# Rows of the input set apart in DRAM by a gap, in a grouped convolution block on eight cores

**Profiler page.** The page is one execution under the profiler, slowest core; times in us unless marked ns, Lnnn a source line. Parts: engine busy times, 40 slices in busy tenths (PEclk is TensorE's granted clock), DMA queues, the critical chain, the costliest instruction groups (busy, mean ns, idle before and its releaser), DMA issues.

```text
span 155.8 us, 1731 instructions; the slowest of 8 cores (154.9 to 155.8 us)
## 1 busy us (share of the span) xinstructions
PE 129.1 (83%) x528; PEld 54.2 (35%) x528; DVE 132.0 (85%) x172; ACT 127.0 (82%) x172; POOL 8.0 (5%) x30
## 2 busy tenths in 40 slices
PE   6261867999999999999999998999995959999700
PEld 2010332333434434334434433434352525553200
DVE  0067989999999999999999999999999999993500
ACT  3024188999999999999999999999998995999400
POOL 4058100000000000000000000000000000000000
PEclk9999999999999999999999999999999995999965
DMA  3999999999999999999999999999999999799895
GB/s 83 255 321 319 312 322 348 348 349 332 331 327 348 341 338 333 345 335 338 340 371 417 342 349 348 353 345 339 350 351 345 359 337 353 275 404 356 321 362 213
DMA packets 7353, 51.61 MB, mean 331 GB/s; under 512 B 816, under 2 KB 944, under 8 KB 5552
## 3 DMA queue, kind: packets, MB, share of 16 engines
q1 hardware_dynamic: 7200, 51.38, 95.3%
q10 hardware_dynamic: 144, 0.12, 0.3%
HBM read 25.81 MB, written 25.69 MB: 331 GB/s over the span
## 4 chain that ended last, share of the span: by engine, by line
DVE 55%; issue 17%; DMA 9%; PE 8%; ACT 5%; SPq 1%; DVEq 0%
DVE s_sb L422 52%; DMA x_sb<-x 9%; PE ps L492 6%; DVE s_sb L410 2%; ACT x_sb L352 2%; ACT ps L346 2%; PE ps L479 2%; ACT s_sb L336 1%; ACT r_sb L325 1%; SPq L236 1%; DVE x_sb L458 0%; DVEq L429 0%
## 5 line engine op out<-in xcount | busy, mean ns | idle before, releaser
L422 DVE SCALAR_TENSOR_TENSOR s_sb<-r_sb,const_sb,s_sb 128x770 f32<-128x770 f32 (+7 forms) x144 | 123.3, 921 | 2.0 <-ACT s_sb L336 0.5
L492 PE MATMUL ps<-s_sb,w_sb 128*128 128x392 f32 x256 | 98.4, 519 | 8.5 <-DVE s_sb L422 4.2
L492 PEld LDWEIGHTS ps<-s_sb,w_sb 128*128 128x128 f32 x256 | 45.1, 192 | 61.8 <-ACT ps L346 24.0
L346 ACT ACTIVATE ps<-x_sb,work_sb 128x784 f32<-128x784 f32 (+1 forms) x72 | 64.7, 900 | 0.0
L352 ACT ACTIVATE x_sb<-ps 128x784 f32<-128x784 f32 (+1 forms) x68 | 53.6, 817 | 3.0 <-PE ps L492 3.0
L479 PE MATMUL ps<-x_sb,const_sb 128*32 128x392 f32 x256 | 27.5, 544 | 8.0 <-DMA x_sb<-x 5.1
L325 ACT ACTIVATE r_sb<-ps,work_sb 128x784 f32<-128x784 f32 (+1 forms) x18 | 17.5, 975 | 9.0 <-PE ps L479 6.4
L479 PEld LDWEIGHTS ps<-x_sb,const_sb 128*32 128x32 f32 x256 | 6.7, 114 | 26.1 <-issue 13.9
L336 ACT ACTIVATE s_sb<-r_sb,work_sb,const_sb 128x784 f32<-128x784 f32 (+1 forms) x11 | 11.4, 1034 | 0.1
L382 DVE TENSOR_SCALAR sq_in<-const_sb 128x7 f32<-128x7 f32 x1 | 0.2, 172 | 7.9 <-DMA const_sb<-consts 7.9
L410 DVE TENSOR_SCALAR s_sb<-r_sb,const_sb,work_sb 128x784 f32<-128x784 f32 (+1 forms) x7 | 4.4, 626 | 1.5 <-POOL work_sb L297 1.5
(11 more groups left out here) (29 smaller groups left out, 6.4 us busy)
## 6 DMA issues: line engine op xcount, KB each, us to landing
out<-x_sb SPq DMA_DIRECT2D x32, 784.0 KB, 9.4
x_sb<-x SPq DMA_DIRECT2D x14, 1568.0 KB, 40.4
x_sb<-x SPq DMA_DIRECT2D x4, 784.0 KB, 29.3
const_sb<-consts ACTq DMA_DIRECT2D x1, 117.5 KB, 7.0
```

Source lines behind the costliest of these rows:

```text
L346: nc.scalar.activation(pair(t), by_bank(on_chip(c, k, k + 1)), ACT.Identity, bias=bias4[:, k:k + 1]).then_inc(seeded, 1)
L422: nc.vector.scalar_tensor_tensor(dst, rows(r_rows(lo + dr, hi + dr), dc), tap_column(dr, dc), dst, ALU.mult, ALU.add).then_inc(done, 1)
L492: last = nc.tensor.matmul(bank(t, h), w2_sb[:, k * P:(k + 1) * P], s_rows(top, top + HALF_ROWS), start=False, stop=True, skip_group_check= ...
```

**Timings so far.**

| what | before |
| --- | --- |
| median time (2 runs, 157.27 to 157.72) | 157.49 us |
| profiled execution: time, span of its slowest core | 157.49 us, 155.8 us |
| VectorE, TensorE, ScalarE busy | 132.0, 129.1, 127.0 us |
| DMA moved, mean rate | 51.61 MB, 331 GB/s |
| queue of loads and stores, share of 16 engines' span | 95.3% |
| full load, half load, store: issue to landing (median) | 40.4, 29.3, 9.4 us |

**Reference program.**

```python
h = group_conv1x1(x, w1, b1)                       # 512 -> 128 channels, 8 groups
h = relu(bn(h, bn1)); h = channel_shuffle(h, 8)
h = bn(bn(depthwise3x3(h, dw_w, dw_b), bn2), bn3)
h = bn(group_conv1x1(h, w2, b2), bn4)              # 128 -> 512 channels
return relu(x + h)                                 # x: (32, 56, 56, 512) float32
```

**Patch.** The host puts zeros behind each row of x, so that in a full chunk the rows begin 13568 bytes apart (53 times 256) and in a half chunk 6912 bytes apart (27 times 256). The load takes the same bytes as before from each row. x in DRAM grows from 25.7 MB to 27.8 MB for a core. SBUF, the stores and the output are untouched.

```diff
+ROW_UNIT = 64
+X_ROW = {2 * HALF: 53 * ROW_UNIT, HALF: 27 * ROW_UNIT}
+
+
+def x_block(c):
+
+    return P * sum(X_ROW[pixels(b)] for b in range(c))
...
         def dram(buf, c):
-            return buf[first_pixel(c) * C:(first_pixel(c) + pixels(c)) * C].rearrange("(p f) -> p f", p=P)
+            block = buf[x_block(c):x_block(c + 1)].rearrange("(p f) -> p f", p=P)
+            return block[:, 0:KC * pixels(c)]
...
-        chunks = [x_cores[core, first_pixel(c):first_pixel(c) + pixels(c)].transpose(2, 1, 0).reshape(-1)
-                  for c in range(N_CHUNKS)]
+        chunks = []
+        for c in range(N_CHUNKS):
+            rows = np.zeros((P, X_ROW[pixels(c)]), np.float32)
+            rows[:, :KC * pixels(c)] = x_cores[core, first_pixel(c):first_pixel(c) + pixels(c)].transpose(2, 1, 0)\
+                .reshape(P, -1)
+            chunks.append(rows.reshape(-1))
```

**Estimate beforehand.** The prediction took DMA engines and VectorE as both full, with the chain following first loads, VectorE's taps and last output. It summed 157.5 - 0.2 us for the first loads = 157.3 us, range 155.3 to 159.2.

**After the run.** The edit hardly moved the run time (+0.4%).

The changed kernel took 158.22 us (median of 28 runs) beside 157.59 us of the kernel before (27 runs): 0.63 us more, a ratio of 1.004 with a 95% interval of 1.0029 to 1.0050. It is slower, by a little that is clear of noise. Ratios, and the mean spans further down, leave out the few executions in which a die ran at a lower clock, such as one of 161.23 us. The profiled execution took 158.43 us, and the span of its slowest core, core 2, was 156.7 us.

What follows compares the result with a forecast made beforehand.

Steps and rivals of the forecast that it cites:

- The step that failed: DMA share of 0.87 and 0.90 at 130 to 150 us: 2.3 us of slack, swallowing reads 3% slower.
- a perfect order of addresses: Loads: could win about 3% of some 75 us, 2.3 us, not on the chain beyond the first loads.
- the chain of waits: Whole kernel: 14.29 us of first loads, VectorE's taps to 127 us, last matmuls and output to 147.7 us, then stores.
- the first loads: First 8 us at 254 GB/s: 2.03 MB at 342 would land at most 2 us sooner; 0.2 us taken.
- the packets: Loads and stores: 7353 packets stay as they are; each 12544-byte row is already one, which the gap cannot split or merge.
- The prediction's other way: Loads lose DRAM locality: reads 8% slower, 6 us more loading, 2.3 us slack, end near 161.2 us; over 2% slower 0.10.

**Why the prediction was wrong.**

**The outcome and its cause.** The change made the kernel 0.63 us slower (158.22 beside 157.59 us, ratio 1.004, 1.0029 to 1.0050), because loads from rows 13568 bytes apart run a little slower than from rows 12544 bytes apart, and the kernel's end is tied to the end of its loads: the last load landed at 83.2 instead of 82.3 us, on the mean of the cores. With the spare bytes put behind each chunk instead of between its rows, same addresses for the chunks and same size of x, the kernel took 157.57 us beside 157.64 (ratio 0.9996). With the gaps in 16 of the 18 chunks it took 158.19 us (1.0035); with the gaps in the first two alone 157.61 us (0.9998). The slowest core shows more of it than the others: with the gaps in 16 chunks the mean span of the cores grew by 0.39 us, the time by 0.55 us. Why the cores drift apart as well stays open.

**Forecast: no change, 157.3 us, 0.2 us faster.** The measured 158.22 us lies within the range, 155.3 to 159.2, and within 2%, but the direction was wrong. It was wrong in one step of the sum and in one reading of the profile.

**The step that failed: "the DMA share of 0.87 and 0.90 at 130 to 150 us leaves 2.3 us of slack, so reads 3% slower would be swallowed".** There is no slack. In the kernel before, SyncE's queue waited for a load 4 times (36.3 us) and for an earlier store 26 times (56.8 us), and never for an engine that computes. Each store is let out when one a few places before it has landed, by the code no more than two at a time for the last eight, so the DMA engines can idle for part of that stretch while the relay itself has no pause. The last store began 3.5 us after its data had been written. The test: with a half chunk of 0.80 MB loaded once more, some 2.4 us of loading whose data no engine waits for, the kernel took 159.07 beside 156.50 us (ratio 1.0163), all of it handed on, and the DMA share at 130 to 150 us was still 0.83 to 0.87. In all eleven profiles, of before, after and nine variants, the time from the last load's landing to the last store's, on the mean of the cores, is between 71.6 and 72.6 us, while the last load landed anywhere from 80.8 to 84.4 us. That stretch scatters by as much as 1 us between executions, so the 0.85 us by which the loads ended later in one pair of profiles can't be followed to the end in that pair (last store landed at 154.9 and 155.0 us); that a delay is handed on is shown by the larger one of 2.4 us, and by loads of 0.46 MB less, estimated at 1.37 us, which made the mean span of the cores 1.32 us shorter.

By the same step the prediction put at nothing whatever the new addresses do to the loads behind the first ones. It estimated that a perfect order of addresses could win 3% of the loading, which none of its rows gives, and left that out as not on the chain. The loads are on the chain, and none of the four other distances tried was better than 12544 bytes.

**The reading behind it: the chain of waits.** The chain that the profile prints ran through VectorE's taps for 52% of the span and ended with the last output at 147.7 us, 8 us before the span's end; the prediction added "the last stores follow" and took VectorE for what sets the end. After the change that last output was written at 147.6 us on the slowest core, whose span was 0.9 us longer (146.7 and 146.9 us on the mean of the cores): the chain of computing had hardly moved, and the time had. Nor do they go together from core to core: before the change one core wrote its last output at 145.1 us and ended at 155.4, another at 148.5 and ended at 155.2. The loads, too, ended at 82.3 us and not near 78 us, as the prediction had it: there the last full load landed, with two half ones behind it.

**The term of the sum that was mis-sized: the first loads, minus 0.2 us.** Nothing came of them. VectorE's first tap went from 12.8 to 13.0 us, the slowest core's rate over the first stretch was 250 GB/s where it had been 254, and the gap in the first two chunks alone changed nothing (0.9998).

**Right: the packets.** The count stayed at 7353 and the bytes at 51.61 MB; the gap splits and merges nothing. From that it doesn't follow that a packet takes as long: the mean 12544-byte read took 601.9 ns instead of 598.1, 0.6% more, which is an estimated 0.5 us over some 75 us of loading. The last load landed 0.85 us later (83.2 beside 82.3 us). Whether unevenness makes up the rest isn't shown: the 16 shares of a full load landed over 3.20 us instead of 2.80, but over 3.35 us in the run with the gap in the first two chunks alone, which lost nothing. The prediction's other way, reads 8% slower and an end at 161.2 us, had the right direction, a slowing more than ten times too large and a loss of 3.7 us where 0.63 us came; it too took 2.3 us off as slack, and its 1 us for the first loads isn't in its sum.

**What it is about the rows.** The loss doesn't go in proportion to the bytes skipped: with a gap of 256 bytes the ratio was 1.0063 (1.0042 to 1.0084), with 1024 1.004, with 4096 1.0088 (1.0067 to 1.0110). Nor, as far as 64 bytes go, that rows no longer touch: with rows left 12544 apart and 64 bytes of each unread the ratio was 0.9993, while the same reads without any break, 12480 apart, gave 1.0027 (1.0006 to 1.0047), a mean span 0.40 us longer. With 256 bytes of each row unread at the old distance the ratio was 0.9933, which is 1.05 us of an expected saving of 1.37, and the mean span of the cores fell by 1.32 us. So the distance at which rows begin is the likelier cause: all four distances other than 12544 (12480, 12800, 13568, 16640) were slower than it. Why 12544 is the better one stays open; that 12480 isn't a multiple of 128 bytes may play a part, which wasn't tried alone, and a small cost of a break of 256 bytes isn't excluded.

The Trainium skill, in "DMA: Bandwidth & Descriptors", section "Latency and other measured facts", tells of rates that fall at row distances of large powers of two and come back with a pad of 4 KiB on each row, and gives as the remedy either such a pad or contiguous rows. The direction of the first remedy doesn't carry over to these rows, whose distance is no power of two: a pad of 4096 bytes made the kernel 0.88% slower here. Contiguous rows, the second remedy, were best at 12544 bytes, but being contiguous isn't enough here: at 12480 bytes they were 0.5 us slower than the same reads with a break at the old distance. No run here tried distances of the size that the page speaks of.

**What to carry to other kernels.**

A DMA share under 1 near the end is slack only if the queue that issues the transfers waits there for something else than transfers: read the queue's own waits before an idle share is put into a sum. Where each transfer is let out by the landing of an earlier one, the kernel's end moves with the end of the loads, 2.57 us for some 2.4 us here, though VectorE's last output (146.9 us) stayed where it was. And a gap between rows in DRAM isn't free or helpful by itself: keep rows that follow each other without one unless another distance proves itself in repeated runs. The landing of the last load is a useful second sign: 82.3 to 82.7 us in the profiles of the kernel before and of the two runs with dense full loads beside it, 83.0 and 83.2 us in the two with the gap of 1024 bytes.

**What the runs showed of the hardware.**

- The time of a load depends on how far apart its rows lie in DRAM, at the same packet count and size: 598.1 ns for a packet with rows 12544 bytes apart, 601.9 ns at 13568, with all eight cores loading. Two more profiles with full loads of rows 12544 apart had 595.5 and 597.6 ns, one more with 13568 had 601.9 ns.
- The mean packet doesn't tell when a load has landed. Rows 16640 apart had the mean of rows 13568 apart (602.3 and 601.9 ns), but the first and the last of a load's 16 shares landed 4.31 us apart instead of 3.20, and the last load landed 0.9 us later. Smaller differences in this spread say nothing: with dense full loads it was 2.67, 2.80 and 3.35 us in three profiles.
- Between two groups of runs the kernel before differed more (157.64 and 156.50 us, 0.7%) than by the change (0.4%): only runs of one group can be compared at this size. Whether the chip or something else made the difference isn't on record.
